# Last attention layer: K and Q of the first graph stacked inside SBUF, its row norm in two halves, statistics aggregated by GpSimd

### What does this kernel compute?

```python
x = _layernorm(x + _L2_gnn_ref(...))        # graph convolution, ends in a batch norm
x = _layernorm(x + _L3_gnn_ref(x, L3_gnn_W, adj))

def _L3_gnn_ref(h, W, adj):                 # 4 heads of 32 channels
    qkv = (h @ W).reshape(Bn, Nn, 3, H, HEAD_DIM).transpose(2, 0, 3, 1, 4)
    q, k, v = qkv[0], qkv[1], qkv[2]
    mask = jnp.where(adj == 0, -jnp.inf, 0.0)
    scores = einsum('bhid,bhjd->bhij', q, k) / sqrt(HEAD_DIM) + mask
    out = einsum('bhij,bhjd->bhid', softmax(scores), v)

def _layernorm(x, eps=1e-05):
    m, v = mean(x, -1), var(x, -1)
    return (x - m) / sqrt(v + eps)
```

### Which lines change?

Graph 0's K and Q parts go from SBUF to SBUF, in 48 transfers of 32 partitions (16 for K, 16 for each half of Q), ordered by head, each head with a semaphore of its own. Graph 0's affine map (ScalarE one half, VectorE the other), transposes, sum, statistics and norm run in two halves of 4 tiles. For all graphs of the merged stage VectorE's `bn_aggr` is left out, and GpSimd forms mean and variance from the two halves of `bn_stats`: 9 instructions in 6 dependent steps instead of 4 in 3. The order changes: on ScalarE K and Q of graph 0 follow the norm of graph 1, the norm of the last graph comes after the first exponential, and on VectorE the low parts of K and Q follow the statistics of graph 2.

```diff
+class RowNormSums(RowNormScalar):
+    def vector(self, nc, dve, y, n, slot):
+        for t in range(self.width):
+            nc.vector.bn_stats(self.stats[:, slot, t, :], y[:, t, :]).then_inc(self.mv_ready, 1)
...
+    def pool(self, nc, pool, n, slot):
+        own = 5 + 8 * n
+        stats, neg_mean, var = self.stats[:, slot], self.mv[:, slot, :, 0], self.mv[:, slot, :, 1]
+        pool.wait_ge(self.mv_ready, (n + 1) * self.width)
+        self.wait_slot(pool, n)
+        nc.gpsimd.tensor_tensor(self.sums[:], stats[:, :, 1:3], stats[:, :, 4:6], ALU.add).then_inc(self.pool_own, 1)
+        nc.gpsimd.tensor_tensor(self.diff[:], stats[:, :, 1], stats[:, :, 4], ALU.subtract).then_inc(self.pool_own, 1)
+        pool.wait_ge(self.pool_own, own + 2)
+        nc.gpsimd.tensor_tensor(self.mv[:, slot], self.sums[:], self.factors[:, 0:2, :].rearrange("p k w -> p w k"), ALU.mult)\
+            .then_inc(self.pool_own, 1)
+        nc.gpsimd.tensor_tensor(self.diff[:], self.diff[:], self.diff[:], ALU.mult).then_inc(self.pool_own, 1)
+        pool.wait_ge(self.pool_own, own + 4)
+        nc.gpsimd.tensor_tensor(self.ve[:, slot, :], var, self.consts[:, 0, :], ALU.add).then_inc(self.pool_own, 1)
+        nc.gpsimd.tensor_tensor(self.diff[:], self.diff[:], self.factors[:, 2, :], ALU.mult).then_inc(self.pool_own, 1)
+        pool.wait_ge(self.pool_own, own + 6)
+        nc.gpsimd.tensor_tensor(self.ve[:, slot, :], self.ve[:, slot, :], self.diff[:], ALU.add).then_inc(self.pool_own, 1)
+        pool.wait_ge(self.pool_own, own + 7)
+        nc.gpsimd.tensor_tensor(self.rstd[:, slot, :], self.ve[:, slot, :], self.consts[:, 1, :], ALU.pow).then_inc(self.pool_own, 1)
+        pool.wait_ge(self.pool_own, own + 8)
+        nc.gpsimd.tensor_tensor(self.shift[:, slot, :], neg_mean, self.rstd[:, slot, :], ALU.mult).then_inc(self.terms_ready, 1)
...
+            def stack_first(parts, dst, h, half, sem):
+                for g, part in enumerate(parts):
+                    sp.dma_start(as_f32(dst[g * HD:(g + 1) * HD, h, half]), as_f32(part[h * HD:(h + 1) * HD, half])).then_inc(s[sem], 16)
...
-            stage_k(0)
-            stack_k(0, 0)
-            stage_q(0)
-            stack_q(0, 0)
-            stack_q(0, 1)
+            k_parts, q_parts = (first_k[0], first_k[1]) * 2, (hi_s, hi_s, lo_s, lo_s)
+            halves = [slice(n * BANK, (n + 1) * BANK) for n in range(HALVES)]
+            done(sp, "x_left", ORDER.index((K, 1)) + 1)
+            sp.sem_inc(s["passed"], 1)
+            for h in range(2):
+                stack_first(k_parts, k4[0], h, slice(0, N), f"kq{h}")
+            done(sp, "x_left", ORDER.index((Q, 0)) + 1)
+            sp.sem_inc(s["passed"], 1)
+            for h in range(2):
+                stack_first(q_parts, q4, h, halves[0], f"kq{h}")
+            for h in range(2, NH):
+                stack_first(k_parts, k4[0], h, slice(0, N), f"kq{h}")
+                stack_first(q_parts, q4, h, halves[0], f"kq{h}")
+            done(sp, "x_left", ORDER.index((Q, 1)) + 1)
+            sp.sem_inc(s["passed"], 1)
+            for h in range(NH):
+                stack_first(q_parts, q4, h, halves[1], "q_in1")
...
                 if b == 0 and st < 2:
-                    pe.wait_ge(s["y2_done"], NB - 1 + st)
-                if st == 0:
-                    pe.wait_ge(s["k_in"], LOADS * (b + 1))
-                    pe.wait_ge(s["q_in0"], LOADS * (b + 1))
+                    pe.wait_ge(s["y2_done"], NB + st)
+                if b == 0 and st % 2 == 0 and st < 8:
+                    first_stacked(pe, (h,))
...
             def step(at, st):
+                if at(st) == (0, 0, 0):
+                    normalise(NB - 1)
                 if ahead := at(st + 1):
                     exponential(*ahead)
...
-            for b in range(NB):
-                norm2.scalar(nc, act, y2[:, b % 2], keep.x_all[:, b * BC:(b + 1) * BC].rearrange("p (t c) -> p t c", c=C), b, b % 2)
-                for kind, n in ORDER[2 * b:2 * b + 2]:
-                    prepare(0, 0, kind, n)
+            for n in range(HALVES):
+                tiles = slice(n * NT // 2, (n + 1) * NT // 2)
+                norm1.scalar(nc, act, y2[:, 0, tiles, :], keep.x_all[:, 0:BC].rearrange("p (t c) -> p t c", c=C)[:, tiles, :], n, n)
+                prepare(0, 0, X, n)
+            normalise(1)
+            for kind, n in ORDER[2:6]:
+                prepare(0, 0, kind, n)
+            normalise(2)
+            for kind, n in ORDER[6:8]:
+                prepare(0, 0, kind, n)
+            for b in range(3, NB - 1):
+                normalise(b)
...
+            affine(0, slice(BANK, N))
+            for n in range(HALVES):
+                dve.wait_ge(s["z_ps"], n + 1)
+                add_products(0, slice(n * BANK, (n + 1) * BANK))
+                dve.wait_ge(s["y2_done"], n + 1)
+                norm1.vector(nc, dve, y2[:, 0, 4 * n:4 * n + 4, :], n, n)
+            for b in range(1, NB):
+                dve.wait_ge(s["z_ps"], b + 2)
+                if b == 2:
+                    normed(dve, 1)
+                norm2.wait_slot(dve, b - 1)
+                add_products(b)
                 if BY_SCALAR <= b + 2 < NB:
...
+                    affine(b + 2)
+                dve.wait_ge(s["y2_done"], b + 2)
+                norm2.vector(nc, dve, y2[:, b % 2], b - 1, (b - 1) % 2)
+                if b == 2:
+                    for kind, n in ORDER[2:6]:
+                        prepare(0, 0, kind, n)
```

More of the change, by code:

```diff
@@ L156, in scalar, with __init__, pool_init @@
                                  scale=self.rstd[:, slot, t:t + 1]).then_inc(self.normed, 1)
+class RowNormSums(RowNormScalar):
+    def __init__(self, m, width, passed):
+        self.width, self.act_passed = width, passed
+        self.stats, self.mv = m.sb("ln_stats", [P, 2, width, 6]), m.sb("ln_mv", [P, 2, width, 2])
+        self.sums, self.diff = m.sb("ln_sums", [P, width, 2]), m.sb("ln_diff", [P, width])
+        self.ve, self.rstd, self.shift, self.consts = (m.sb(f"ln_{n}", [P, 2, width]) for n in ("ve", "rstd", "shift", "consts"))
+        self.factors = m.sb("ln_factors", [P, 3, width])
+        self.mv_ready, self.pool_own, self.normed = m.sem("ln_mv_ready"), m.sem("ln_pool_own"), m.sem("ln_normed")
+        self.terms_ready = m.sem("ln_terms_ready")
+    def vector(self, nc, dve, y, n, slot):
+        for t in range(self.width):
+            nc.vector.bn_stats(self.stats[:, slot, t, :], y[:, t, :]).then_inc(self.mv_ready, 1)
+    def pool_init(self, nc, pool):
+        pool.sem_inc(self.normed, 2 * self.width)
+        nc.gpsimd.memset(self.consts[:, 0, :], EPS).then_inc(self.pool_own, 1)
+        nc.gpsimd.memset(self.consts[:, 1, :], -0.5).then_inc(self.pool_own, 1)
+        for k, value in enumerate((-0.5, 1.0 / C, 0.25)):
+            nc.gpsimd.memset(self.factors[:, k, :], value).then_inc(self.pool_own, 1)
+        pool.wait_ge(self.pool_own, 5)
+    def pool(self, nc, pool, n, slot):
[18 more added lines that the diff above has]
+        nc.gpsimd.tensor_tensor(self.shift[:, slot, :], neg_mean, self.rstd[:, slot, :], ALU.mult).then_inc(self.terms_ready, 1)
@@ L1308, in layer3 @@
         y2 = keep.r_f[:, :, 1, :].rearrange("p g (t c) -> p g t c", c=C)
-        norm2 = RowNormScalar(Mem(nc, ctx, "l2n"), NT)
+        passed = m.sem("passed")
+        norm1, norm2 = RowNormSums(Mem(nc, ctx, "l2f"), NT // 2, passed), RowNormSums(Mem(nc, ctx, "l2n"), NT, passed)
         xT = m.sb("xT", [P, N])
@@ L1327, in layer3 @@
         s = {n: m.sem(n) for n in (
-            "passed", "x_cur", "x_ps", "x_left", "hi_done", "k_out", "q_out", "k_in", "q_in0", "q_in1",
+            "x_cur", "x_ps", "x_left", "hi_done", "k_out", "q_out", "kq_in", "q_in1", "kq0", "kq1", "kq2", "kq3",
             "s_ps", "l_done", "e_done", "et_ps0", "et_ps1", "et_done0", "et_done1", "v_ps", "oT_done", "o_ps",
@@ L1331, in layer3 @@
             "z_act", "z_dve", "z_ps", "y2_done")}
+        s["passed"] = passed
         CREDIT = {"l_done": 2, "et_ps1": 4, "et_done0": 1, "et_done1": 1, "v_ps": 2, "x_cur": 1, "oT_done": 1, "o_ps": 2, "x_left": 1,
@@ L1347, in normed, with first_stacked @@
         def normed(eng, graphs):
-            eng.wait_ge(norm2.normed, (graphs + 2) * NT)
+            if graphs == 1:
+                eng.wait_ge(norm1.normed, (HALVES + 2) * NT // 2)
+            else:
+                eng.wait_ge(norm2.normed, (graphs + 1) * NT)
+        def first_stacked(eng, heads):
+            for h in heads:
+                eng.wait_ge(s[f"kq{h}"], 8 * 16)
         @block.sync
@@ L1360, in stage_k @@
                 sp.sem_inc(s["passed"], 1)
-                stage(keep.k_stage, "k_out", first_k if b == 0 else (hi_s[:], lo_s[:]))
+                stage(keep.k_stage, "k_out", (hi_s[:], lo_s[:]))
             def stage_q(b):
@@ L1367, in stage_q @@
                 stage(keep.q_stage, "q_out", (hi_s[:], lo_s[:]))
+            def stack_first(parts, dst, h, half, sem):
+                for g, part in enumerate(parts):
```

(91 more changed lines are left out.)

### What did one profiled run look like?

The page is one execution under the profiler, slowest core; times in us unless marked ns, Lnnn a source line. Parts: engine busy times, 40 slices in busy tenths (PEclk is TensorE's granted clock), DMA queues, the critical chain, the costliest instruction groups (busy, mean ns, idle before and its releaser), DMA issues. The chain is left out here.

```text
span 1502.9 us, 26556 instructions
## 1 busy us (share of the span) xinstructions
PE 1416.0 (94%) x9428; PEld 1096.9 (73%) x9428; DVE 1034.8 (69%) x2091; ACT 902.9 (60%) x1652; POOL 275.9 (18%) x417
## 2 busy tenths in 40 slices
PE   5999999989999999999989863999999999999997
PEld 4788888878888888888868532666667676666665
DVE  4988888843233342252378576889889898989897
ACT  3666666662132141141333546989889898989896
POOL 1234444420010010020190013011111111111112
PEclk9999999999999999999989986999999999999999
DMA  7000000010000000000000006152533425251510
GB/s 227 1 1 1 0 0 0 0 38 1 0 1 0 0 0 0 0 0 0 1 0 0 0 0 167 40 135 66 122 90 97 114 70 137 48 148 36 149 40 15
DMA packets 39934, 65.66 MB, mean 44 GB/s; under 512 B 4384, under 2 KB 22176, under 8 KB 39840
## 3 DMA queue, kind: packets, MB, share of 16 engines
q1 hardware_dynamic: 39840, 64.44, 16.4%
HBM read 43.46 MB, written 20.97 MB: 43 GB/s over the span
## 5 line engine op out<-in xcount | busy, mean ns | idle before, releaser
L1635 DVE CUSTOM_DVE_ANT_0 l_e_s<-l_pS,keep_neg_a 128x1024 f32<-128x1024 f32 x256 | 312.1, 1219 | 25.4 <-PE l_pS L1492 25.4
L1575 ACT ACTIVATE l_e_s<-l_e_s,l_rmin 128x1024 f32<-128x1024 f32 x256 | 296.5, 1158 | 9.8 <-DVE l_rmin L1635 9.3
L1476 PEld LDWEIGHTS l_pE<-keep_ident,l_e_s 128*128 128x128 f32 x2048 | 221.7, 141 | 91.5 <-issue 81.1
L1476 PE MATMUL l_pE<-keep_ident,l_e_s 128*128 128x128 f32 x2048 | 278.9, 279 | 2.6 <-ACT l_et L1583 1.5
L1492 PE MATMUL l_pS<-l_k,l_q 128*128 128x512 f32 x512 | 192.6, 458 | 19.1 <-DMA l_q<-q_stage 18.5
L1583 ACT COPY l_et<-l_pE 128x512 f32<-128x512 f32 x256 | 149.0, 582 | 31.2 <-PE l_pE L1476 28.6
L1644 DVE COPY l_et<-l_pE 128x512 f32<-128x512 f32 x192 | 132.0, 688 | 21.5 <-PE l_pE L1476 21.4
L1506 PE MATMUL l_pV<-l_et,l_v_n 128*32 128x256 f32 x2048 | 136.4, 385 | 0.0
L109 POOL TENSOR_TENSOR l_ln_ve<-l_ln_mv,l_ln_consts 128x2 f32<-128x2 f32 x64 | 12.8, 200 | 653.1 <-DVE l_ln_mv L96 653.1
L428 ACT ACTIVATE l_e_s<-l_e_s,l_rmin 128x1024 f32<-128x1024 f32 x64 | 73.8, 1152 | 86.4 <-DVE l_rmin L545 86.2
L360 PE MATMUL l_pV<-l_et,l_h_n 128*128 128x256 f32 x512 | 121.1, 379 | 1.4 <-DVE l_y L559 1.3
(11 more groups left out here) (239 smaller groups left out, 2709.7 us busy)
## 6 DMA issues: line engine op xcount, KB each, us to landing
l_k<-k_stage SPq DMA_DIRECT2D x32, 512.0 KB, 8.0
l_q<-q_stage SPq DMA_DIRECT2D x64, 256.0 KB, 5.2
keep_x_all<-in_x SPq DMA_DIRECT2D x8, 512.0 KB, 7.2
l_a_f<-in_adj SPq DMA_DIRECT2D x8, 512.0 KB, 10.4
q_stage<-l_hi_s SPq DMA_DIRECT2D x8, 512.0 KB, 2.7
q_stage<-l_lo_s SPq DMA_DIRECT2D x8, 512.0 KB, 3.7
out_x<-l_y SPq DMA_DIRECT2D x32, 128.0 KB, 1.9
k_stage<-l_hi_s SPq DMA_DIRECT2D x7, 512.0 KB, 2.7
```

The lines of the kernel that those rows point to most:

```text
L1476: last = nc.tensor.transpose(pE[k][:, j * P:(j + 1) * P], e_s[:, st % 4, (4 * k + j) * P:(4 * k + j + 1) * P], keep.ident[:])
L1575: nc.scalar.activation(e_s[:, st % 4, :], e_s[:, st % 4, :], ACT.Exp, bias=rmin[:, st:st + 1], scale=-1.0, accum_out=rsum[:, st // 8, st % ...
L1635: nc.vector.tensor_tensor_reduce(out=e_s[:, st % 4, :], in0=pS[st % 2][:].rearrange("p a b -> p (a b)"), in1=keep.neg_a[:, 2 * ib + i2, :] ...
```

### How fast was the old version?

| | |
|---|---|
| median time | 1506.46 us |
| profiled execution, its time / span | 1504.67 / 1502.9 us |
| mean granted clock of TensorE | 0.976 |
| TensorE busy | 1416.0 us (94%) |
| VectorE busy | 1034.8 us (69%) |
| ScalarE busy | 902.9 us (60%) |
| GpSimd busy | 275.9 us (18%) |

### Did it help?

About level: a run takes 0.19% less time than it did.

The changed kernel takes 1503.6 us (median of 20 runs, 1501.38 to 1504.69) against 1506.52 us before (20 runs): ratio 0.9981, 95% interval 0.9974 to 0.9988. It is 2.9 us faster, inside the stated range and by less than 0.3%. The profiled execution's span is 1501.8 us.

What follows compares the result with a forecast made beforehand. The norms of the other graphs were to bound attention's start: 905.8 + 10.6 + 10.6 + 9.8 = 936.8 us, step 1's exponential 3.2 us sooner. Forecast 1503.0 us, 8 in 10 between 1499.5 and 1506.5.

Steps and rivals of the forecast that it cites:

- The trip of graph 0's K and Q through DRAM: TensorE's first score matmul waits 18.5 us for Q; without the trip, K and Q are in place long before wanted.
- Most of those 18.5 us turn into a wait for the norms: Before attention's first exponentials: the 18.5 us are mostly not gained; step 1's exponential starts only 3.2 us sooner.
- the norms' cycle: Sum to sum in one of two slots: from about 9.9 us to about 10.6, near 9.8 for graph 7.
- the 5.5 us feared for it: Rival: GpSimd's chain takes 5.5 us, not 3.6; kernel about 1509 us; slower by over 0.3% given 0.08.
- The step that was mis-sized: Start of the norm chain: low parts of graph 0's K and Q ready near 905.8 us, then graph 3's sum starts.
- the sum said: 905.8 + 10.6 + 10.6 + 9.8 = 936.8 us for graph 7's norm; step 1's exponential near 936.9, not 940.1.
- Halves and new order: Merged stage's start: graph 0's halves should bring its K and Q forward, low parts ready near 905.8 us.

### Why was the prediction right, and where it was off?

- **The trip of graph 0's K and Q through DRAM is what the change removes with profit: right.** Before, TensorE waited 18.5 us at the first score matmul for Q on its way through DRAM. With nothing changed but the stacking inside SBUF the kernel took 1501.71 us against 1505.38 and, on another chip, 1500.88 against 1505.40. With everything but the stacking it took 1505.09 us against 1505.38, no gain that the times can show, and TensorE again waited 10.7 us for Q; in its trace ScalarE's exponential of step 1 came 1.1 us sooner.
- **Most of those 18.5 us turn into a wait for the norms: right.** The other graphs' norms went on during the trip. The last ended at 933.8 us, and the first exponential of the attention started at 938.95, so ScalarE stood idle for only 5.18 us. With the wait gone, an exponential starts within 0.1 us of the last norm's end in every kernel with the stacking: that of step 1 where the last norm comes after the first exponential, as in the changed kernel, else that of step 0, with step 1's 1.1 us behind.
- **Aggregating on GpSimd lengthens the norms' cycle, the time from one graph's sum to the sum two graphs later: right, and well sized.** 10.6 us per cycle and 9.8 for the last graph were forecast, 10.54, 10.57 and 9.87 measured, and 3.6 us for GpSimd's chain against 3.6; the 5.5 us feared for it did not come. (The 3.4 us given as VectorE's part of the cycle before leaves out the aggregates; with them it is 4.0, and the cycle of 9.9 us holds them.) This is the part of the change that costs: with VectorE's aggregation put back and all else kept, the cycles were 9.88 and 9.89 us and the time 1500.56 us, 2.0 us below the changed kernel's 1502.58 on the same chip; from the start of the stage to the end, its trace is 2.3 to 2.7 us shorter. The Trainium skill, "GPSIMD Engine Reference", section "4.1 Engine selection", says to take VectorE rather than GpSimd for elementwise work on a tile. The traces point the same way, 0.62 us of aggregation on VectorE against 1.2 us more on GpSimd, though they compare VectorE's own aggregation and not the same elementwise steps on both engines.
- **The step that was mis-sized: the low parts of graph 0's K and Q (each is split into a high and a low part) ready near 905.8 us, 19.8 after the start of the stage.** The prediction gave no working for this term. They were ready after 20.99 us (908.06 against 887.07), and graph 3's sum began with them, at 907.98. In TensorE's queue graph 2's eight transposes stand behind those of graph 0's second half, and ran only at 900.23 us; graph 2's sum waited 6.5 us for them, until 902.18, and the low parts stand behind graph 2's statistics on VectorE. Part of the delay is GpSimd's longer chain for graph 0's halves: with the aggregation on VectorE graph 3's sum began 20.24 us after the start (908.83 - 888.59) in place of 20.91. This 1.1 us is why the exponential of step 1 came 2.3 us sooner and not 3.2 as the sum said.
- **The time itself: close, in part by chance.** It fell by 2.9 us where 3.5 were forecast, of which the sum explained 3.2. Two traces of the changed kernel are 2.2 and 2.6 us shorter than the one before from the start of the stage on; the rest of the 2.9 lies within the scatter.
- **Halves and new order, forecast to bring K and Q forward,** do so but are worth little: with both, the stacking and VectorE's aggregation, the kernel took 1500.56 us, with the stacking alone 1500.88 on the same chip, no difference that the runs can tell. In the traces step 10's exponential comes 65.65 and 66.27 us after the start, 0.6 apart.

The main cause of the measured outcome: the stacking inside SBUF takes some 4 us off (3.7 and 4.5 us on two chips), no more because ScalarE was busy with the norms of the other graphs until 5.18 us before its first exponential. The aggregation on GpSimd lengthens exactly that chain of norms and gives back 2.0 us by the times, 2.3 to 2.7 by the traces.

### What carries over to other kernels?

When a long wait is removed, look for what ended just ahead of it: the gain is the distance to that, here 5.18 us on ScalarE and not 18.5. Moving work off a busy engine pays only if that engine limits. In a ring of two slots, where a graph's sum waits for the norm two graphs back, the latency of every dependent step counts, and three more steps of GpSimd (1.2 us) cost more than the 0.6 us of VectorE that they replaced. A bundle of changes with a net gain should be taken apart: one part here cost some 2 us, and the kernel without it was the better one.

### What did the runs show of the hardware?

An earlier start of attention did not come through in full. With the stacking alone, counted from the start of the merged stage, step 1's exponential came 5.3 us sooner than before, step 10's only 4.4 (952.38 - 886.11 against 956.68 - 886.00). The first stretches of attention in the two kernels, the one before first (us, busy of PE, PEld, DVE, ACT, POOL, granted clock, DMA share, GB/s):

```profile
935.00:940.00 5.00, 3.07 (x6) 1.66 (x6) 2.32 (x4) 1.05 (x1) 0.00 (x0) 0.50 0.93 185
940.00:945.00 5.00, 4.95 (x25) 4.18 (x25) 3.28 (x8) 4.21 (x10) 0.00 (x0) 0.64 0.00 0
```

```profile
930.00:935.00 5.00, 0.54 (x2) 0.00 (x0) 1.64 (x4) 4.30 (x11) 1.53 (x3) 0.50 0.38 93
935.00:940.00 5.00, 4.94 (x20) 4.54 (x21) 1.92 (x3) 3.83 (x8) 0.00 (x0) 0.50 0.43 105
940.00:945.00 5.00, 4.75 (x31) 3.41 (x30) 4.34 (x7) 4.87 (x10) 0.00 (x0) 0.96 0.18 43
```

With the stacking alone TensorE was nearly idle (0.54 us of 5), then ran 4.94 us of 5 at 0.50, that is 1.2 GHz, before it was granted 0.96; 1.0 is 2.4 GHz. Before, too, attention started at 0.50, and had 0.64 in its second stretch. In the Trainium skill, "TensorE: Matmul & The Clock Gate", section "What's actually happening", the throttled state is the default and activity lifts it; these rows agree. Of the 0.9 us, 0.5 were lost from step 2's exponential to step 3's (940.11 - 936.75 with the stacking alone, 944.81 - 941.94 before). With the stacking alone the clock was at 0.50 throughout, before it was 0.71 and 1.00 in the last two of these us. The other 0.4 were lost by step 6, with the clock already back, and what took them is open. That the slower clock cost the 0.5 us is likely but was not tried.

The small transfers were cheap to land but not to issue. Of the changed kernel, 884 to 990 us (KB each, median us from issue to landing), and the queue of the first eight:

```profile
l_k<-l_k SPq DMA_DIRECT2D x16, 128.0 KB, 2.3
...
l_q<-l_hi_s SPq DMA_DIRECT2D x16, 64.0 KB, 2.0
```

```profile
906.98 5.04 SPq L1430 DMA_DIRECT2D l_k<-l_k  x8
```

Each landed in 2.0 to 2.3 us, but took 0.63 us to issue (5.04 / 8), so Q, ready at 908.06, was first issued at 912.14. It cost nothing here, as graph 6's sum, for which the first score matmul waited too, began only at 923.29. GpSimd's power took 1.02 us for 4 columns and 1.65 for 8, against 0.20 to 0.22 us for most of its sums and products. So the power is the step to look at first in such a chain of norms; no run here shortened it.
